# The dummy products on PE in the block behind the experts: 29 to none

## The chip, the cores and the metric

The kernel runs on all eight cores of one Trainium2 chip, two dies of four cores each. Each core has a matrix engine (PE, also TensorE), a vector engine (DVE), a scalar engine (ACT), GpSimd (POOL) and SyncE (SP), which issues transfers. Each engine works off its own queue in order, and they wait for each other through semaphores. The cores share nothing in this kernel. The time is the device time of the slowest core, in microseconds (us).

## What is computed

The model has two layers with modulated norms. The work is a sequence of 2 x 1024 tokens of 128 features. Layer 0 is windowed attention and a mixture of experts; layer 1 is a bidirectional Mamba2 block and a feed-forward block in which only 4 of 16 slices of the hidden layer count for each token. The change lies in layer 1:

```python
h = _layernorm(x, axis=-1) * (1 + ca) + sa
x = x + ga * _L1_attn_ref(h, ...)      # rms norm, projections, causal conv of 4 taps, silu, scan, gated rms norm
h = _layernorm(x, axis=-1) * (1 + cb) + sb
x = x + gb * _L1_ffn_ref(h, ...)

# _L1_ffn_ref
prob = jax.nn.softmax(xf @ w_router + b_router, axis=-1)
_, idx = jax.lax.top_k(prob, TOP_K)
mask = (idx[:, :, None] == jnp.arange(N_BLOCKS)[None, None, :]).any(axis=1)
h = jax.nn.relu(jnp.einsum('nd,ebd->neb', xf, w1b) + b1b[None])
y = jnp.einsum('neb,ebd,ne->nd', h, w2b, mask) + b2
```

## The kernel before

Each core owns 256 tokens of one sequence and computes a window of 264 (4 more on each side). Everything is held with the 128 features on the partitions and the tokens as columns. The stages follow each other: attention, a norm, the experts (`window_moe`), and then `window_tail`, the block behind the experts, with all of layer 1 in it. `window_tail` is one block with one program per engine. There is no scheduler: the order on each engine is the order in which the code is written, and waits are written by hand.

On PE the block runs like this. The centring product (L2733) and two small products of weights (L2735) come first. Then follows a norm: `mean_squares` (L2720) makes the mean square of each token with products of one column, ACT takes the root, DVE the reciprocal, and `over_features` (L2728) spreads it over the features again. Beside it L2744 multiplies weights. A second norm follows in the same way. Then come the products for the time step (L2754), and the 48 instructions of the convolution (L2768) with two pairs for the gate (L2763). The scan is replaced by its last term, as the decay leaves nothing of the carry; a flag is computed that says if this holds.

What follows are the token scalars: products of one or two columns (L2775, L2776, L2780, L2787) that sum over features, short DVE steps on 8 numbers per partition, a root on ACT, and L2794, which spreads the result. L2799 and L2802 project the outcome. A third norm (L2807, L2812) leads to the feed-forward block: router logits (L2820), hidden layer (L2823), and on DVE the softmax and the choice of 4 of 16 (L2996 to L3007). The mask is transposed (L2827), copied by ACT, spread by L2832, multiplied into the hidden layer by DVE (L3012), and L2835 makes the output.

Between these products stand calls `pad(k)`. Each issues `TAIL_FILL[k]` products of a zero tile `g.still`, 512 columns of bf16, into the bank `tail_spare`, whose contents nobody reads at that time. The helper is `fill` (L1775). `pad(11)` stands ahead of the transposes of the mask and `pad(10)` behind them; the others stand in the order of their numbers. A product of PE in fp32 shows as two instructions in the profile.

```python
TAIL_FILL = (1, 1, 2, 1, 2, 4, 3, 4, 2, 2, 1, 6)

def pad(k):
    fill(nc, g, spare[:, :], TAIL_FILL[k])
```

Of the kernel before, what the change touches and what calls it, by code (L numbers as in the profile page):

```python
# [1771 lines left out]
def fill(nc, g, bank, times):  # L1772

    for _ in range(times):
        nc.tensor.matmul(bank, g.still[:, 0:P], g.still[:, 0:BANK], start=True, stop=True, skip_group_check=True)  # L1775
# [837 lines left out]
    return f, [(dst, src, f.s_load) for dst, src in pairs]  # L2613


TAIL_FILL = (1, 1, 2, 1, 2, 4, 3, 4, 2, 2, 1, 6)


def window_tail(nc, g, w, m, f, out):
# [6 lines left out]
    with ExitStack() as ctx:  # L2626
# [86 lines left out]
        def _(pe):  # L2713
            def pad(k):
                fill(nc, g, spare[:, :], TAIL_FILL[k])

# [473 lines left out]
```

## Time and profile before

| | us |
|---|---|
| median of three runs | 220.9 |
| the three runs | 218.12, 220.9, 234.89 |
| the profiled execution | 219.66 |
| its span on the slowest core (core 2) | 217.7 |
| spans of the eight cores | 213.9 to 217.7 |
| PE busy on core 2 | 182.6 (84%) |
| DVE busy on core 2 | 111.1 (51%) |
| ACT busy on core 2 | 92.3 (42%) |
| POOL busy on core 2 | 74.9 (34%) |

The span runs from the first to the last instruction of a core. The time of a run also holds what lies around it. The profile was taken on all cores; where no core is named, a row is of core 2. A granted clock of 1.00 is the full TensorE clock of 2.4 GHz and 0.50 is 1.2 GHz. Engines overlap, so that busy shares say little by themselves; what counts is the chain of steps that ended last. In it "issue" is time in which an engine waited for nothing that the profile shows.

### The profile page before, as it was taken

What the parts mean: (1) busy time and instruction counts of PE and PEld (TensorE: products, weight loads), DVE (VectorE), ACT (ScalarE), POOL (GpSimd) and SP (SyncE); (2) the same over time, 40 slices, a digit from 0 to 9 for tenths busy, and PEclk for the clock granted to TensorE, in tenths of its full rate; (3) what the DMA queues carried; (4) which work ended last, traced back from release to release, by engine and by line L of the source; (5) the groups of instructions that cost most, each with busy time, mean ns of one, the idle gap of its engine ahead of it and who ended that gap; (6) DMA issues with size and microseconds to landing.
All of it is one profiled execution on the core that took longest, in us unless ns stands there. A gap on an engine that the chain in (4) does not pass through costs nothing. (4 is left out here: it accounts for less than half of the span.)

```text
span 217.7 us, 3749 instructions; the slowest of 8 cores (213.9 to 217.7 us)
## 1 busy us (share of the span) xinstructions
PE 182.6 (84%) x1304; PEld 145.2 (67%) x1304; DVE 111.1 (51%) x370; ACT 92.3 (42%) x235; POOL 74.9 (34%) x111
## 2 busy tenths in 40 slices
PE   0365999999996989878675999999999989999950
PEld 0143468885874867753664999999998657877530
DVE  6122156558898144403785365566656545523530
ACT  2321421116757165634871355555552055842400
POOL 0000223556799812100393355555557020000000
PEclk9999996558999555899996799999999999877886
DMA  4895799800000000000998000000000000000000
GB/s 110 257 280 104 169 312 291 220 1 0 3 6 0 3 0 0 5 0 11 408 313 282 0 2 3 2 0 0 3 0 3 0 2 0 5 0 0 0 3 30
DMA packets 6042, 15.38 MB, mean 71 GB/s; under 512 B 2755, under 2 KB 4035, under 8 KB 5507
## 3 DMA queue, kind: packets, MB, share of 16 engines
q1 hardware_dynamic: 6019, 15.10, 23.5%
q8 instruction: 11, 0.18, 0.3%
q14 instruction: 12, 0.10, 0.1%
HBM read 14.97 MB, written 0.13 MB: 69 GB/s over the span
## 5 line engine op out<-in xcount | busy, mean ns | idle before, releaser
L2523 DVE TENSOR_TENSOR own_TP<-own_TP,own_rb_ps 128x264 f32<-128x264 f32 x44 | 18.9, 429 | 22.6 <-PE own_rb_ps L2549 22.6
L2428 ACT ACTIVATE own_SG<-own_g_ps 128x264 f32<-128x264 f32 x46 | 18.1, 392 | 24.8 <-PE own_g_ps L2362 24.8
L2439 POOL TENSOR_TENSOR own_eWL<-own_W_late,own_eWH 128x256 fp32r<-128x256 f32 x28 | 20.7, 740 | 15.6 <-ACT own_eWH L2419 15.6
L2360 PE MATMUL own_g_ps<-own_Hh,own_eWH 128*128 128x264 f32 x46 | 21.4, 466 | 2.1 <-ACT own_SG L2428 1.5
L2106 PEld LDWEIGHTS own_qk_bank<-own_wU,own_wqk 128*128 128x128 f32 x96 | 16.1, 250 | 6.6 <-issue 5.3
L2106 PE MATMUL own_qk_bank<-own_wU,own_wqk 128*128 128x128 f32 (+1 forms) x96 | 18.1, 337 | 1.6 <-PEq L1871 1.0
L2297 ACT ACTIVATE own_PR<-own_s_bank,own_NM 128x80 f32<-128x80 f32 x48 | 11.7, 326 | 14.6 <-DVE own_NM L2194 14.6
L2556 PE MATMUL own_acc<-own_TP,own_W_late 128*128 128x264 f32 x56 | 17.6, 401 | 0.0
L2529 DVE TENSOR_TENSOR own_TP<-own_SG,own_u_ps 128x264 f32<-128x264 f32 x38 | 16.0, 422 | 1.9 <-PE own_u_ps L2362 1.9
L2225 POOL TENSOR_TENSOR own_S<-own_S,own_cs 128x256 f32<-128x256 f32 x16 | 13.6, 853 | 9.2 <-DVE own_S L2179 9.2
L2178 DVE TENSOR_TENSOR own_T<-own_qk_bank,own_cs 128x256 f32<-128x256 f32 (+1 forms) x24 | 9.0, 377 | 13.3 <-PE own_qk_bank L2106 13.0
L2549 PE MATMUL own_rb_ps<-own_RT,own_esel 128*128 128x264 f32 x44 | 14.2, 322 | 0.0
L2362 PE MATMUL own_u_ps<-own_Hl,own_eWH 128*128 128x264 f32 x46 | 13.4, 292 | 0.0
L2361 PE MATMUL own_g_ps<-own_Hh,own_eWL 128*128 128x264 f32 x46 | 13.4, 292 | 0.0
L2360 PE MATMUL own_u_ps<-own_Hh,own_eWH 128*128 128x264 f32 x46 | 13.4, 290 | 0.0
L2361 PE MATMUL own_u_ps<-own_Hh,own_eWL 128*128 128x264 f32 x46 | 13.3, 290 | 0.0
L2362 PE MATMUL own_g_ps<-own_Hl,own_eWH 128*128 128x264 f32 x46 | 13.3, 289 | 0.0
L2069 PE MATMUL own_s_bank<-own_K,own_Q 64*64 64x80 f32 (+1 forms) x192 | 12.8, 295 | 0.0
L2069 PEld LDWEIGHTS own_s_bank<-own_K,own_Q 64*64 64x64 f32 (+1 forms) x192 | 10.0, 154 | 3.4 <-issue 2.8
L2269 ACT ACTIVATE own_PT<-own_pt_bank 80x512 f32<-80x512 f32 x12 | 7.0, 592 | 12.1 <-PE own_pt_bank L2081 12.0
L2360 PEld LDWEIGHTS own_g_ps<-own_Hh,own_eWH 128*128 128x128 f32 x46 | 9.1, 198 | 4.4 <-issue 2.6
L2556 PE MATMUL own_acc<-own_TP,own_eW 128*128 128x264 f32 x36 | 11.9, 414 | 0.0
(286 smaller groups left out, 411.0 us busy)
## 6 DMA issues: line engine op xcount, KB each, us to landing
own_W_late<-in_wm SPq DMA_DIRECT2D x1, 3840.0 KB, 18.2
own_eW<-in_wm SPq DMA_DIRECT2D x2, 768.0 KB, 7.8
own_eW<-in_wm SPq DMA_DIRECT2D x1, 1536.0 KB, 13.7
own_W_late<-in_wm SPq DMA_DIRECT2D x1, 1536.0 KB, 6.0
own_wqk<-in_wqk SPq DMA_DIRECT2D x1, 1024.0 KB, 7.3
own_wmod<-in_wmod SPq DMA_DIRECT2D x2, 384.0 KB, 8.4
own_wc<-in_cws SPq DMA_DIRECT2D x1, 768.0 KB
own_wv<-in_wv SPq DMA_DIRECT2D x1, 512.0 KB, 10.7
```

The source lines that it names most:

```text
L2069: mm = nc.tensor.matmul(s_bank[SEG * s:SEG * s + rows(n), u % 2, j * KEYS:(j + 1) * KEYS], Q[DH * odd:DH * (odd + 1), par, QG * hh + j, ro ...
L2106: mm = nc.tensor.matmul(qk_bank[:, i % 2, h, 0:width(n, i)], a.wqk[:, 2 * i + h, :], queries(n, w.U) if is_query(i) else tokens(n), start= ...
L2225: nc.gpsimd.tensor_tensor(S[:, i % TURNS, :, at], S[:, i % TURNS, :, at], turn_at(n, i, 1), ALU.mult).then_inc(s_sin, 1)
L2360: nc.tensor.matmul(out, high, moving_high, start=start, stop=False, skip_group_check=True)
L2361: nc.tensor.matmul(out, low, moving_high, start=False, stop=False, skip_group_check=True)
L2362: return nc.tensor.matmul(out, high, moving_low, start=False, stop=stop, skip_group_check=True)
L2428: nc.scalar.activation(SG[:, c % 2, :], g_ps[:, c % 2, :], ACT.Silu).then_inc(s_silu, 1)
L2439: nc.gpsimd.tensor_tensor(e.WL[:, c % SPLIT_SLOTS, :, :], loaded(c, slice(0, 2)), e.WH[:, c % SPLIT_SLOTS, :, :], ALU.subtract).then_inc(e ...
L2523: nc.vector.tensor_tensor(TP[:, k % RING, :], TP[:, k % RING, :], rb_ps[:, k % 2, :], ALU.mult).then_inc(s_hh, 1)
L2529: nc.vector.tensor_tensor(TP[:, c % RING, :], SG[:, c % 2, :], u_ps[:, c % 2, :], ALU.mult).then_inc(s_t, 1)
L2549: nc.tensor.matmul(rb_ps[:, c % 2, :], e.sel[:, k * P:(k + 1) * P], RT[:, :], start=True, stop=True).then_inc(s_rb, 1)
L2556: nc.tensor.matmul(acc[:, 0:n], loaded(c, 2), TP[:, c % RING, :], start=c == 0, stop=c == CHUNKS - 1, skip_group_check=True).then_inc(s_do ...
```

## The change

All twelve numbers of `TAIL_FILL` become zero, so that `pad` issues nothing.

```diff
-TAIL_FILL = (1, 1, 2, 1, 2, 4, 3, 4, 2, 2, 1, 6)
+TAIL_FILL = (0,) * 12
```

29 products of 128x512 bf16 are gone from PE's queue. The queues of DVE, ACT, POOL and SP are the same, and so are all waits.

PE's queue at the start of the block, first norm (`still` is the zero tile, `wX` the window, `w2SQ` the squares, `w2R` the reciprocal roots):

```order
-L1775 MATMUL own_tail_spare<-own_still 128x512
 L2733 MATMUL own_tail<-own_wX,center 128x264
 L2735 MATMUL own_tail<-own_wp,own_op 128x128 x2
-L1775 MATMUL own_tail_spare<-own_still 128x512
 L2720 MATMUL own_tail_small<-mean_col,own_w2SQ 88x1 x3
-L1775 MATMUL own_tail_spare<-own_still 128x512 x2
 L2728 MATMUL own_tail<-ident,own_w2R 128x88 x3
 L2744 MATMUL own_tail<-ident,own_ZTG 128x128
```

The dummies ahead of L2733, L2720 and L2728 are gone, and the real products keep their order.

PE's queue in the token scalars (`BC` is the product of the two projections of the state, `XZ` the gated input, `WT` the factor of each token and head):

```order
 L2780 MATMUL own_tail<-ones,own_BC 128x1 x4
-L1775 MATMUL own_tail_spare<-own_still 128x512 x3
 L2787 MATMUL own_tail_small<-own_half,own_XZ 128x2 x4
-L1775 MATMUL own_tail_spare<-own_still 128x512 x4
 L2794 MATMUL own_tail_spare<-ident,own_WT 64x128 x4
 L2794 MATMUL own_tail<-ident,own_WT 64x128 x4
```

L2787 now stands right behind L2780, and L2794 right behind L2787.

PE's queue in the routing (`w3XN` is the third norm's result, `MK` the mask of each token, `MKT` its transpose, `HR` the hidden layer):

```order
-L1775 MATMUL own_tail_spare<-own_still 128x512 x2
 L2820 MATMUL own_tail<-own_wra,own_w3XN 128x16 x2
 L2823 MATMUL own_tail<-own_w3XN,own_w1a 128x256 x4
-L1775 MATMUL own_tail_spare<-own_still 128x512 x6
 L2827 MATMUL own_tail_small<-own_fidentb,own_MK 16x128 x2
-L1775 MATMUL own_tail_spare<-own_still 128x512
 L2832 MATMUL own_tail<-own_MKT,own_fsel 128x256
 L2835 MATMUL own_tail<-own_HR,own_w 128x256 x4
```

The transposes L2827 now stand right behind the hidden layer L2823, and L2832 right behind the transposes.

## Rows read from the trace of the kernel before

**Rows 1.** Page, part 2: busy tenths of PE and granted clock in 40 slices

```profile
PE   0365999999996989878675999999999989999950
...
PEclk9999996558999555899996799999999999877886
```

**Rows 2.** Spans and mean granted clock of the cores

```profile
core 0: 213.9 us, clock 0.938
core 1: 216.0 us, clock 0.886
core 2: 217.7 us, clock 0.871
...
core 4: 215.7 us, clock 0.939
```

**Rows 3.** Table by stretch, core 2: engines' busy us (instructions), PEclk, DMA

```profile
174.70:183.10 8.40, 7.91 (x55) 5.23 (x55) 3.74 (x12) 4.80 (x9) 1.50 (x5) 1.00 0.00 1
```

**Rows 4.** Chain that ended last, core 2: start us, us, what

```profile
177.72 0.90 PE own_tail L2728 x6
...
180.97 0.90 PE own_tail L2728 x6
...
183.13 5.60 PE own_tail L2768 x48
...
192.28 0.81 PE own_tail_spare L1775 x3
...
208.32 2.40 PE own_tail L2835 x8
```

**Rows 5.** Timeline, core 2: start us, us, engine, line, what, idle before

```profile
195.08 0.17 DVE L2961 TENSOR_TENSOR own_WT<-own_S_tok,own_oR 128x8 f32<-128x8 f32 x1
...
195.54 1.12 PE L2794 MATMUL own_tail_spare<-ident,own_WT 128*64 128x128 f32 x8
...
205.66 0.18 DVE L3007 TENSOR_SCALAR own_MK<-own_fPR 128x32 bf16<-128x32 f32 x1
...
206.69 0.30 PE L2827 MATMUL own_tail_small<-own_fidentb,own_MK 128*16 128x128 bf16 x2
```

**Rows 6.** Timeline, core 0, the same places

```profile
191.62 0.59 PE L1775 MATMUL own_tail_spare<-own_still 128*128 128x512 bf16 x2
...
192.05 0.95 PE L2787 MATMUL own_tail_small<-own_half,own_XZ 128*128 128x2 f32 x8
...
194.27 0.66 PE L2794 MATMUL own_tail_spare<-ident,own_WT 128*64 128x128 f32 x8 [0.38 <-DVE own_WT L2961]
...
202.94 0.18 DVE L3007 TENSOR_SCALAR own_MK<-own_fPR 128x32 bf16<-128x32 f32 x1
...
203.29 0.28 PE L2827 MATMUL own_tail_small<-own_fidentb,own_MK 128*16 128x128 bf16 x2
...
206.99 0.48 DVE L3015 SCALAR_TENSOR_TENSOR own_XO<-own_tail,mod,own_XO 128x256 f32<-128x256 f32 x1 [1.17 <-PE own_tail L2835]
```

**Rows 7.** Timeline, core 1, the same places

```profile
193.12 0.95 PE L2787 MATMUL own_tail_small<-own_half,own_XZ 128*128 128x2 f32 x8
...
195.49 1.12 PE L2794 MATMUL own_tail_spare<-ident,own_WT 128*64 128x128 f32 x8
...
209.09 0.48 DVE L3015 SCALAR_TENSOR_TENSOR own_XO<-own_tail,mod,own_XO 128x256 f32<-128x256 f32 x1 [1.18 <-PE own_tail L2835]
```

**Rows 8.** Table by stretch, core 1, before and in a low clock

```profile
191.00:194.20 3.20, 3.20 (x28) 2.81 (x28) 1.12 (x6) 2.12 (x4) 0.00 (x0) 1.00 0.00 0
194.20:197.60 3.40, 3.40 (x21) 1.98 (x20) 1.30 (x8) 0.30 (x1) 0.00 (x0) 0.50 0.00 0
```

**Rows 9.** Timeline, core 0, products of L2124

```profile
94.33 2.02 PE L2124 MATMUL own_v_bank<-own_OT,own_wo 128*128 128x128 f32 x16 [0.74 <-issue]
```

**Rows 10.** Timeline, core 1, products of L2124

```profile
94.97 3.53 PE L2124 MATMUL own_v_bank<-own_OT,own_wo 128*128 128x128 f32 x16 [0.74 <-issue]
```

**Rows 11.** Table by stretch, core 0, in the experts

```profile
112.40:115.80 3.40, 0.69 (x6) 0.48 (x4) 3.16 (x10) 1.33 (x5) 3.27 (x5) 0.99 0.97 316
115.80:122.60 6.80, 5.72 (x23) 5.31 (x24) 2.50 (x8) 1.78 (x5) 1.45 (x2) 0.50 0.41 133
```

## Prediction

> **What bounds the kernel now.** I read the clock line of the page first. It gives the TensorE clock granted in each fortieth of the span: near full before slice 34, then eights and sevens while PE is busy at nine tenths [rows 1]. The spans of the cores come next: 213.9 to 217.7 us, and the slowest (core 2) is one of those whose mean clock is low [rows 2]. The table by stage shows the block behind the experts beginning at about 174.7 us, and its norm part running at clock 1.00 [rows 3]. The chain of work that ended last shows that PE is on the path nearly all the way from there: two short spreads of 0.90 us, the convolution products (L2768) at 5.60 us, 0.81 us of dummies ahead of L2787, and the last products (L2835) at 2.40 us [rows 4]. So the block is a chain of small steps in which PE is either the step itself or waits for a vector or scalar step. Three places matter below: the norm part (174.8 to 183 us), the token scalars (190 to 197 us), and the routing (203 to 208 us).
>
> **What the change takes away.** 29 products of 512 columns: 11 in the norm part (pads 0 to 5), 7 around L2787 (pads 6 and 7), 4 around the last norm (pads 8 and 9), 7 around the transposes of the mask (pads 11 and 10). Nothing reads what they write, and nothing else moves. Their cost is only what they hold up:
> - Pad 6 stands between two ready products. On core 2 it is 0.81 us of the chain [rows 4]; on core 0 at full clock two of its three products have records, from 191.62 us, and L2787 starts at 192.05 us [rows 6]: 0.43 us for two, so 0.6 us for three. All of it comes back, since the table load beside it on ACT ends early enough.
> - Pad 11 is six products ahead of the transposes that wait for the mask. On core 2 the mask ends at 205.66 + 0.18 = 205.84 us and the transposes start at 206.69 us [rows 5]; a step otherwise follows its releaser by about 0.05 us, so 0.80 us comes back. On core 0 it is 203.29 against 203.12 us [rows 6]: 0.12 us.
> - Pad 7: on core 2 the scalars end at 195.08 + 0.17 us and L2794 starts at 195.54 us [rows 5], 0.24 us back; nothing at full clock.
> - The other nine pads end before the step that they stand ahead of is released, or within 0.1 us of it. They are hidden by the ACT and DVE steps of the norms; I take 0.1 us for all.
>
> The gain is 0.6 + 0.12 = 0.7 us (0.75 with the small rest) on a core at full clock, and 0.81 + 0.80 + 0.24 + 0.1 = 2.0 us on core 2.
>
> **What it may cost.** No row shows the block without dummies, so this term is bounded from both sides. The low side is nothing: the clock stays as it is. For the high side, the rows show where the clock falls today. On core 1 it was full from 191.0 to 194.2 us and 0.50 (that is 1.2 of 2.4 GHz) from 194.2 to 197.6 us. In the stretch before the fall PE was busy for all 3.20 us, but with 28 products, most of one or two columns and some of them dummies [rows 8]. Core 0 passed the same place at full clock (its L2794 took 0.66 us [rows 6], that of core 1 1.12 us [rows 7]), so it is a close thing today. With the seven dummies of that place gone PE does less there, and I expect the fall on all cores. The norm part is alike: 55 instructions in 8.4 us [rows 3], eleven of them dummies, and both bursts of statistics move one column each. I expect a fall there too, on most cores, reaching into L2768.
>
> The price of a low clock comes from these rows:
> - Dense products: the same 16 products of L2124 took 2.02 us on core 0 [rows 9] and 3.53 us on core 1 [rows 10], a factor of 1.75. A microsecond of dense work at the low clock thus loses 0.43 us.
> - The token scalars: from the start of L2787 to the start of the last L3015 core 0 needs 206.99 - 192.05 = 14.94 us [rows 6], core 1 209.09 - 193.12 = 15.97 us [rows 7]. One low stretch there costs 1.03 us; L2794 alone goes from 0.66 to 1.12 us.
> - How long it stays low: 3.4 us on core 1 [rows 8], 6.8 us on core 0 after a pause in the experts [rows 11].
>
> With one low stretch of 3.4 us in each place: in the norm part PE is about half of the chain, some 3.5 us (twice 0.90 us, and bursts like them), so 0.75 x 3.5 / 2 = 1.3 us; in L2768, where PE is all of the chain, 3.4 x 0.43 = 1.46 us; in the token scalars 1.03 us; in the routing and L2835, up to 1.46 us, of which I take 1.2 us because part of that stretch waits for DVE. The sum is 5.0 us, the upper end of the mechanism if every stretch is single. The bound above it is a stretch of 6.8 us in one place, 1.46 us more.
>
> The Trainium skill (TensorE: Matmul & The Clock Gate, Part 1) says that the throttled state is the default and that activity releases it. The trace agrees in direction: the low clock of core 1 comes behind the products of one and two columns, not behind L2768.
>
> **The sum.** Core 4 ends at 215.7 us, and its mean clock is that of core 0 [rows 2], which kept it in the block: 215.7 + 4.99 - 0.75 = 219.9 us. Core 1 (216.0 us) already pays the 1.03 us: 216.0 + 3.96 - 0.9 = 219.1 us. Core 2 (217.7 us) pays 1.3 + 1.46 in the norm part and L2768, about 0.7 in the routing since it is at 0.81 there, and gets 2.0 back: 219.2 us. The three land together near 219.5 us. The metric is the slowest of eight, and the places of the falls differ from core to core, so I let one core have a double stretch: 219.9 + 1.46 = 221.4 us. The profiled execution took 219.66 us for a span of 217.7 us, so 1.96 us lie around the span: 223.4 us. Its own time is 0.6% below the median of the three runs, 220.9 us, and 0.7% above the fastest, 218.12 us.
>
> **Rivals.**
> - *A, the forecast (chance 0.58):* the clock falls in the norm part and again later, 221.5 to 227 us, likeliest 223.4 us.
> - *B (0.22):* it falls anew in one place only, the token scalars or the routing, and L2768 runs at full clock. Then 1.0 to 2.5 us are lost, 0.75 to 2.0 us come back: 218.7 to 221.5 us. For it: at 174.7 us PE comes from the dense experts at full clock, and L2768 is dense too, so that the thin part lies between two thick ones.
> - *C, the other side (0.10):* the clock falls nowhere new, the gain alone is left: 217.66 to 219.0 us. It decides if the real products of the norm part and the scalars hold the clock by themselves. For it: core 0 passed the token scalars at full clock; with the dummies gone PE has many short pauses but none as long as that which came before core 0's fall in the experts, where PE was busy for 0.69 of 3.40 us [rows 11]. Against it: core 1's fall without any pause [rows 8]. The skill's rule for the case (same page, Why this matters for your kernels) is that the clock drops after long idle gaps between bursts, and this block would have none. By that rule alone the time would be C's.
> - *D (0.10):* once low, it stays low through L2768 and most of the block. L2768 then loses 0.75 x 5.6 = 4.2 us, and L2823 and L2835 1.4 us each: 227 to 233 us. Against it: L2768 is dense, and core 0's clock came back at 122.6 us in the midst of dense products [rows 11].
>
> **How the numbers follow.** Two per cent, about what a measurement of this kernel can tell from no change, is 4.4 us, which puts the bound between 222.5 us (from 218.12) and 225.3 us (from the median). About three quarters of A (0.44) lie above it, and all of D (0.10): slower 0.54. The rest of A, B and 0.06 of C make same, 0.42. Faster by over 2% would need 4.4 us, more than twice what the rows show the dummies to cost: 0.04, the rest of C. The range takes in A, nearly all of B and the low end of D, 219.0 to 228 us; A alone is 221.5 to 227 us.
>
> **What would show it.** Right: a granted clock of 0.5 on most cores between 177 and 187 us, L2768 taking 6.5 to 7.5 us where it took 5.60 on core 2; a second low stretch near 193 to 199 us on the cores that had none; L2835 at over 3 us on some; and, whatever the clock does, L2787 starting right after L2780 and the transposes within 0.1 us of the mask. Wrong: L2768 at 5.6 us or less on all cores, which leaves B or C; or the low clock held to the end of the block, which is D.

## The result and the profile after

| | before | changed |
|---|---|---|
| median of the runs (us) | 220.81 | 226.75 |
| lowest and highest (us) | 218.12, 234.89 | 225.53, 227.21 |
| ratio to before, 95% interval | | 1.032 (1.025 to 1.039) |
| profiled execution (us) | 219.66 | 227.21 |
| its slowest core's span (us) | 217.7 | 225.1 |

The changed kernel is 3.2% slower. The run of 234.89 us was disturbed and the comparison leaves it out. Two rows of the page, busy tenths of PE and granted clock in 40 slices:

```profile
PE   0165899999996989878648999999999698979860
...
PEclk9999999999999555999995899999999955876655
```

Against [rows 1] slices 33 and 34 have gone from 9 to 5, and the last three from 8, 8, 6 to 6, 5, 5. The mean clock fell with it on cores 0 and 1 [rows 2], from 0.938 and 0.886; on core 2, which had been granted 0.81 for much of the block, it stayed:

```profile
core 0: 221.3 us, clock 0.886
core 1: 225.1 us, clock 0.808
core 2: 225.1 us, clock 0.869
```

The chain that ended last on core 2, in the form of [rows 4]:

```profile
180.04 1.58 PE own_tail L2728 x6
...
184.70 1.59 PE own_tail L2728 x6
...
186.94 1.02 PE own_tail_small L2754 x4
187.96 7.98 PE own_tail L2768 x48
...
198.02 0.88 PE own_tail L2780 x8
198.90 0.91 PE own_tail_small L2787 x8
...
214.39 3.80 PE own_tail L2835 x8
```

L2728 takes 1.58 us where it took 0.90, and L2768 7.98 us where it took 5.60. Pad 6 is gone: L2787 follows L2780 without a gap. L2835 takes 3.80 us where it took 2.40. The table by stretch on core 2 (us, busy time of PE, PEld, DVE, ACT and POOL with instructions, then PEclk) says why:

```profile
176.30:179.50 3.20, 1.76 (x13) 1.14 (x12) 1.42 (x4) 2.19 (x4) 1.50 (x5) 1.00 0.01 3
179.50:193.20 13.70, 11.93 (x56) 10.57 (x58) 5.96 (x24) 6.44 (x11) 0.00 (x0) 0.50 0.00 1
193.20:200.00 6.80, 6.60 (x58) 5.80 (x54) 2.12 (x8) 4.26 (x9) 0.00 (x0) 1.00 0.01 2
200.00:206.80 6.80, 5.74 (x26) 4.70 (x27) 2.59 (x17) 0.68 (x2) 0.00 (x0) 0.50 0.00 0
206.80:210.20 3.40, 2.36 (x16) 2.03 (x17) 1.35 (x6) 1.54 (x2) 0.00 (x0) 0.99 0.00 0
210.20:218.00 7.80, 6.71 (x17) 4.02 (x16) 3.22 (x16) 2.24 (x6) 0.00 (x0) 0.50 0.00 0
```

The clock falls at 179.5 us, in the first norm, and stays at 0.50 for 13.7 us. It is low again from 200.0 to 206.8 us, and from 210.2 us to the end of the work. PE had been busy for 1.76 of the 3.20 us before the first fall. The places of [rows 5] and [rows 6], on core 2:

```profile
201.06 1.12 PE L2794 MATMUL own_tail_spare<-ident,own_WT 128*64 128x128 f32 x8 [1.26 <-DVE own_WT L2961]
...
212.34 0.18 DVE L3007 TENSOR_SCALAR own_MK<-own_fPR 128x32 bf16<-128x32 f32 x1
...
212.58 0.38 PE L2827 MATMUL own_tail_small<-own_fidentb,own_MK 128*16 128x128 bf16 x2
...
214.39 3.78 PE L2835 MATMUL own_tail<-own_HR,own_w 128*128 128x256 f32 x8 [0.57 <-DVE own_HR L3012]
```

The steps that waited for dummies are faster, as predicted: the transposes start 0.06 us after the mask (212.34 + 0.18 against 212.58 us). But what was full speed is not: L2794 takes 1.12 us where core 0 took 0.66 before.

Since the cores do not start together, I give the block's own time in us, from the end of the experts' last step (L2531) to the end of L3015, split at four places. Core 0 before, whose clock was full through the block, stands beside core 2 after:

| from the end of L2531 to | before, core 0 | changed, core 2 | added since the row above |
|---|---|---|---|
| start of L2768 | 8.53 | 11.03 | 2.50 |
| end of L2763 | 14.42 | 19.52 | 2.60 |
| end of L2802 | 22.86 | 29.89 | 1.93 |
| start of L2835 | 30.29 | 37.53 | 0.21 |
| end of L3015 | 32.88 | 41.92 | 1.80 |

The block is 9.04 us longer. The slowest core of the profiled execution before (core 2) needed 36.78 us for it, since its clock was granted at 0.81 from 187.4 us on, with 3.4 us at 0.50 in between. Against that core the loss is 5.1 us. The other 2.3 of the 7.4 us between the spans, 225.1 and 217.7, lie ahead of the block, whose code is the same (it began at 174.5 us on core 2 before and at 176.9 us now). All later times of the block are counted in the same way.

### The profile page after: what moved, and what is told of

Same layout as the page of the kernel before. It is cut to its first block and busy times, and to the rows that moved or that the text cites. A ratio compares the mean times of both kernels' runs of the same rounds, so it can differ in the third digit from the quotient of the medians.

```text
span 225.1 us, 3691 instructions; the slowest of 8 cores (220.1 to 225.1 us)
## 1 busy us (share of the span) xinstructions
PE 184.7 (82%) x1275; PEld 150.4 (67%) x1275; DVE 110.9 (49%) x370; ACT 92.3 (41%) x235; POOL 74.8 (33%) x111
## 5 line engine op out<-in xcount | busy, mean ns | idle before, releaser
L2106 PEld LDWEIGHTS own_qk_bank<-own_wU,own_wqk 128*128 128x128 f32 x96 | 17.5, 272 | 5.9 <-issue 5.3
L2106 PE MATMUL own_qk_bank<-own_wU,own_wqk 128*128 128x128 f32 (+1 forms) x96 | 19.3, 357 | 1.1 <-PEq L1871 1.0
L2225 POOL TENSOR_TENSOR own_S<-own_S,own_cs 128x256 f32<-128x256 f32 x16 | 13.6, 852 | 9.7 <-DVE own_S L2179 9.7
L2269 ACT ACTIVATE own_PT<-own_pt_bank 80x512 f32<-80x512 f32 x12 | 7.0, 591 | 12.1 <-PE own_pt_bank L2081 12.1
## 6 DMA issues: line engine op xcount, KB each, us to landing
own_eW<-in_wm SPq DMA_DIRECT2D x1, 1536.0 KB, 13.6
```

Of the source, the lines that this page charges most:

```text
L2106: mm = nc.tensor.matmul(qk_bank[:, i % 2, h, 0:width(n, i)], a.wqk[:, 2 * i + h, :], queries(n, w.U) if is_query(i) else tokens(n), start= ...
L2225: nc.gpsimd.tensor_tensor(S[:, i % TURNS, :, at], S[:, i % TURNS, :, at], turn_at(n, i, 1), ALU.mult).then_inc(s_sin, 1)
```

## The experiments

The theory: the dummies hold the granted clock, and the loss is the low clock behind the places where they are gone. The rivals: the loss comes from the later places alone; it is an order or overlap in the queue and no clock; the dummies of the later places are pure cost; only idle gaps matter, not what PE's products carry. All kernels differ from before in the table or in `pad` alone. The expectations number the theories; each says what its theory is.

### Which place: the norm part alone, and all but it

```diff
-TAIL_FILL = (1, 1, 2, 1, 2, 4, 3, 4, 2, 2, 1, 6)
+TAIL_FILL = (1, 1, 2, 1, 2, 4, 0, 0, 0, 0, 0, 0)   # dummies in the norm part only
+TAIL_FILL = (0, 0, 0, 0, 0, 0, 3, 4, 2, 2, 1, 6)   # none in the norm part
```

Norm part only:

> Only the 11 dummies of the norm part stay (pads 0 to 5); the other 18 are gone. Theory 1 (the dummies hold the granted clock, each group for the stretch behind it): the clock stays at 1.00 through the norm part, L2768 takes 5.4 to 5.6 us as before instead of 8.0, and the 5 us that the changed kernel lost by the end of L2768 are back. The later falls stay: about 2 us more than before from the end of L2768 to the end of L2802, L2835 at 3.8 us on some cores. Ratio to before 1.005 to 1.015. Theory 2 (the loss comes from the later places alone): ratio 1.03 as in the changed kernel. Theory 3 (a lost overlap in the queue, not the clock): L2768 changes without a change of the granted clock.

None in the norm part:

> Only the 11 dummies of the norm part are gone; the 18 later ones stay. Theory 1: the clock falls at about 177 to 179.6 us and comes back at about 190 to 193 us, L2768 takes 7.8 to 8.0 us, and the block up to the end of L2763 is 5.0 us longer than before; behind it as before, with L2835 at 2.0 us. Ratio 1.02 to 1.025. Theory 2 (the loss comes from the later places alone): ratio 1.00.

With the norm part's dummies alone the ratio is 0.999 (0.995 to 1.003); without them it is 1.021 (1.012 to 1.030). Chain of the first kernel, core 0:

```profile
179.06 0.90 PE own_tail L2728 x6
...
184.48 5.39 PE own_tail L2768 x48
```

Chain of the second, core 1:

```profile
178.85 1.58 PE own_tail L2728 x6
...
186.76 7.64 PE own_tail L2768 x48
```

The eleven dummies of the norm part decide. On all eight cores of the first kernel L2768 starts 8.53 to 8.54 us into the block, as before; on seven of the second it starts at 11.0 to 11.3 us. So the rival that the later places alone do it falls. My expectation of 1.005 to 1.015 for the first was too high. Its later falls are there (L2835 took 3.0 to 3.8 us on four cores), but its slowest core is one that was also granted 0.81 (core 0, 36.01 us for the block, where core 2 before needed 36.78), and it gets the time of pads 6 and 11 back. The later dummies are not worthless for that: the four cores without 0.81 needed 33.7 to 36.9 us, where such cores needed 32.9 to 34.1 us before. In the second kernel the time behind L2763 was not as before, as I had expected: with all its dummies there, the clock fell in the token scalars on all eight cores, for 3.4 or 6.8 us, where four had fallen before.

### The scalars and the mask

```diff
-TAIL_FILL = (1, 1, 2, 1, 2, 4, 3, 4, 2, 2, 1, 6)
+TAIL_FILL = (1, 1, 2, 1, 2, 4, 0, 0, 2, 2, 1, 6)   # none around L2787
+TAIL_FILL = (1, 1, 2, 1, 2, 4, 3, 4, 2, 2, 0, 0)   # none around the mask
```

None around L2787:

> Only the 7 dummies around L2787 (pads 6 and 7) are gone. Theory 1: a low stretch between 193 and 200 us on all cores instead of four of eight; 0.6 us come back before L2787, and 1.0 to 1.7 us are lost behind it. Ratio 1.000 to 1.005 where the slowest core already had the fall before, since then only the gain is left (down to 0.997). Theory 4 (the dummies of this place are pure cost): ratio 0.997 and no new fall.

None around the mask:

> Only the 7 dummies around the mask (pads 11 and 10) are gone. Theory 1: the clock is low during L2835 on part of the cores, which then takes 3.8 us instead of 2.0, with 0.1 us back at the transposes. Ratio 1.00 to 1.01, by where the falls come on the slowest core. Theory 4 (the dummies of this place are pure cost): L2835 stays at 2.0 us on all cores, ratio 1.00 or 0.1 us below.

Ratios: 0.997 (0.994 to 1.001) and 0.998 (0.995 to 1.0004), neither told from no change. The clock did what theory 1 says in both. Without the dummies around L2787 all eight cores have a low stretch of 3.4 or 6.8 us there, where four had one before; core 4:

```profile
192.70:196.10 3.40, 2.14 (x26) 2.05 (x28) 1.41 (x10) 1.48 (x2) 0.00 (x0) 1.00 0.00 0
196.10:199.50 3.40, 3.40 (x13) 2.54 (x10) 1.77 (x11) 0.38 (x1) 0.00 (x0) 0.50 0.00 0
```

Without the dummies around the mask L2835 is slow on seven of eight cores. Timeline, core 2:

```profile
204.77 0.18 DVE L3007 TENSOR_SCALAR own_MK<-own_fPR 128x32 bf16<-128x32 f32 x1
...
205.01 0.28 PE L2827 MATMUL own_tail_small<-own_fidentb,own_MK 128*16 128x128 bf16 x2 [1.12 <-DVE own_MK L3007]
...
206.60 3.68 PE L2835 MATMUL own_tail<-own_HR,own_w 128*128 128x256 f32 x8 [0.57 <-DVE own_HR L3012]
```

The seven cores need 34.2 to 34.5 us for the block, against 32.8 us on core 4, where L2835 is at full clock. In both kernels the slowest core shows no net loss: the loss falls on cores that ended earlier before, or is offset by what comes back. "Pure cost" is refuted by the falls, but what these dummies are worth to the time is below what was measured.

### Twice as many, and dummies that carry nothing

```diff
-TAIL_FILL = (1, 1, 2, 1, 2, 4, 3, 4, 2, 2, 1, 6)
+TAIL_FILL = (2, 2, 4, 2, 4, 8, 6, 8, 4, 4, 2, 12)
```

> Twice the dummies everywhere (58). Theory 1: the granted clock stays at 1.00 on all cores through the block, also in the token scalars where four of eight fell before. The added products cost what they hold up: about 3 x 0.216 us at pad 6, 6 x 0.216 us at pad 11, and smaller parts at pads 5, 7, 8 and 9, some 4 us in all, against 1 us saved on the cores that fell. Ratio 1.01 to 1.02. If the clock still falls, more dummies do not hold it.

The other kernel keeps the table and makes four products of one column of each dummy:

```diff
-                fill(nc, g, spare[:, :], TAIL_FILL[k])
+                for _ in range(4 * TAIL_FILL[k]):
+                    nc.tensor.matmul(spare[:, 0:1], g.still[:, 0:P], g.still[:, 0:1], start=True, stop=True, skip_group_check=True)
```

> Each dummy of 512 columns is replaced by four of one column, so that PE's queue has work at the same places for about as long, but moves almost no data. Theory 1 (what the dummies carry holds the clock): the clock falls as in the changed kernel, L2768 takes about 8 us, ratio 1.03. Theory 5 (it is only idle gaps of PE that let it fall): the clock stays as before, L2768 takes 5.4 to 5.6 us, ratio 1.00.

Doubled: ratio 1.011 (1.003 to 1.020). The clock is full through the block on every core; the table by stretch of core 0:

```profile
174.00:212.00 38.00, 34.98 (x237) 24.87 (x237) 16.77 (x74) 17.07 (x34) 1.50 (x5) 1.00 0.02 5
```

The block takes 36.55 us on all eight cores, within 0.01 us of each other: no core falls any more, but there are 3.67 us of added products on the path, against 32.88 us for a core at full clock before. Narrow: ratio 1.032 (1.023 to 1.040), that of the changed kernel. Its table by stretch and its chain on core 1 (line numbers are one higher than before):

```profile
176.40:179.80 3.40, 2.24 (x29) 1.61 (x28) 1.43 (x4) 2.38 (x5) 1.50 (x5) 0.99 0.01 2
179.80:193.40 13.60, 12.67 (x82) 11.47 (x84) 6.06 (x24) 6.25 (x11) 0.00 (x0) 0.50 0.01 2
```

```profile
180.13 1.58 PE own_tail L2729 x6
...
188.27 7.94 PE own_tail L2769 x48
```

Its first dummies in the timeline, four instructions for one wide product before:

```profile
177.24 0.43 DVE L2898 TENSOR_TENSOR own_IDM<-ident,own_exists 88x264 f32<-88x264 f32 x1 [0.30 <-PEq L2374]
177.24 0.24 PE L2716 MATMUL own_tail_spare<-own_still 128*128 128x1 bf16 x4 [0.83 <-PEq L2374]
```

The same stretch of the block in the kernel before, core 2:

```profile
174.00:177.40 3.40, 2.43 (x17) 1.39 (x16) 1.42 (x4) 2.39 (x5) 1.50 (x5) 1.00 0.01 2
```

This settles the rival on idle gaps. In the stretch before the fall PE's longest wait was 0.8 us, the one at the entry of the block, which the kernel before has too, and the dummies stood in their places, but the clock fell at 179.8 us and stayed low for 13.6 us. PE was busy for 2.24 us of the stretch, against 2.43 us before, so that the queue was nearly as full; what differs most is what the dummies carry. That a full queue alone does not hold the clock can be read from [rows 8] too: it fell on core 1 behind 3.20 us in which PE was always busy. Dummies of other widths were not tried. The same kernel rules out an order or overlap in the queue: with 116 narrow dummies in the block in place of 29 wide ones, at the same places, the loss is that of none.

### Moved off the path

```diff
-TAIL_FILL = (1, 1, 2, 1, 2, 4, 3, 4, 2, 2, 1, 6)
+TAIL_FILL = (1, 1, 2, 1, 2, 3, 0, 6, 2, 2, 1, 5)
```

> The dummies that stand on the path are moved to where PE waits anyway: pad 6 from 3 to 0, pad 7 from 4 to 6, pad 11 from 6 to 5, pad 5 from 4 to 3; 26 in all. Theory 1: L2787 starts 0.6 us earlier, the granted clock is that of before (four or fewer cores fall in the token scalars), and the block is 0.6 to 0.7 us shorter: ratio 0.997. If pad 6 mattered for the clock, more cores fall and the ratio is 1.00 or above.

The three cores whose clock stayed full (0, 1 and 6) need 32.2 us for the block instead of 32.9, as expected. Timeline, core 0:

```profile
192.26 1.03 PE L2787 MATMUL own_tail_small<-own_half,own_XZ 128*128 128x2 f32 x8
...
207.18 0.48 DVE L3015 SCALAR_TENSOR_TENSOR own_XO<-own_tail,mod,own_XO 128x256 f32<-128x256 f32 x1 [1.17 <-PE own_tail L2835]
```

From L2787 to L3015 it is 14.92 us, against 14.94 us in [rows 6]; the 0.6 us came back ahead of L2787. The ratio is 1.001 (0.995 to 1.008), so that it was not shown to beat the kernel before. Four cores of its profile were granted 0.81 and needed 36.2 to 36.3 us; the slowest core is one of them, and this hides the 0.7 us.

### Which of the norm part's dummies

```diff
-TAIL_FILL = (1, 1, 2, 1, 2, 4, 3, 4, 2, 2, 1, 6)
+TAIL_FILL = (1, 1, 2, 0, 0, 0, 3, 4, 2, 2, 1, 6)   # the first norm's four
+TAIL_FILL = (0, 0, 0, 1, 2, 4, 3, 4, 2, 2, 1, 6)   # the second norm's seven
+TAIL_FILL = (0, 0, 0, 0, 0, 4, 3, 4, 2, 2, 1, 6)   # the four ahead of L2754
```

The first norm's four:

> Of the norm part's dummies only the four of its first norm stay (pads 0 to 2); pads 3 to 5 are gone, the later ones stay. Theory 1: the clock holds through the first norm and falls in the second or at the start of L2768, later than without any (there it fell at 2.5 to 5 us of the block), so the low stretch covers less of the norm and as much or more of L2768. L2768 6.5 to 8 us on most cores, 2 to 4 us lost by the end of L2763 on the slowest, ratio 1.01 to 1.02. Theory 6 (the first fall decides all, and the first norm's dummies alone prevent it): L2768 at 5.45 us, ratio 1.00.

The second norm's seven:

> Of the norm part's dummies only the seven of its second norm stay (pads 3 to 5); pads 0 to 2 are gone, the later ones stay. Theory 1: the clock falls on most cores during the first norm, at 2 to 5 us of the block, and the seven dummies bring it back sooner than at 16 us; L2768 takes 5.5 to 7 us, 1.5 to 3 us lost by the end of L2763, ratio 1.005 to 1.015. Theory 6 (once low, it stays low through L2768 whatever stands ahead of it): L2768 at 8 us, 5 us lost, ratio 1.02.

The four ahead of L2754:

> Of the norm part's dummies only the four right ahead of L2754 and L2768 stay (pad 5); pads 0 to 4 are gone, the later ones stay. Theory 1: fall as without any in the first norm, back to full earlier in L2768 than at 16 us of the block, 3 to 5 us lost by the end of L2763, ratio 1.015 to 1.02. If four dummies in a place where PE waits anyway were enough, the loss would be under 1 us.

| dummies kept in the norm part | ratio | L2768 starts at (us) | end of L2763 (us) |
|---|---|---|---|
| none (18 later ones stay) | 1.021 (1.012 to 1.030) | 10.0 to 11.3 | 18.6 to 19.5 |
| four, pads 0 to 2 | 1.008 (1.002 to 1.013) | 8.5 to 8.9 | 16.1 to 17.7 |
| seven, pads 3 to 5 | 1.032 (1.023 to 1.040) | 10.7 to 12.1 | 16.7 to 20.2 |
| four, pad 5 | 1.030 (1.018 to 1.041) | 10.7 to 11.7 | 18.8 to 19.9 |

Pads 0 to 2 carry the clock through both norms. It then falls at 8.0 to 9.7 us of the block, just ahead of L2768 or in it, for 3.4 us on seven cores and 6.8 us on core 2, as theory 1 says (its ratio, 1.01 to 1.02, was a little too high); table by stretch, core 0:

```profile
175.10:184.50 9.40, 7.41 (x54) 5.64 (x56) 4.24 (x15) 4.96 (x10) 1.50 (x5) 1.00 0.00 1
184.50:187.90 3.40, 3.40 (x20) 2.77 (x18) 2.23 (x11) 3.34 (x6) 0.00 (x0) 0.50 0.01 2
```

The later seven do not replace them, and they lengthen the way to L2768. The clock has fallen before they run, and at the low clock they no longer fit the waits that hid them. Chain of that kernel, core 1:

```profile
183.12 0.43 PE own_tail_spare L1775
...
184.28 0.88 PE own_tail_spare L1775 x2
185.16 1.27 PE own_tail L2728 x6
186.43 1.71 PE own_tail_spare L1775 x4
...
188.78 7.57 PE own_tail L2768 x48
```

The four of pad 5 take 1.71 us there and lie on the path. Before they took 0.86 us and cost nothing, since L2768 starts 8.53 us into the block with them and, on five cores of the kernel that keeps pads 0 to 2, without them. On four cores of the kernel with seven, L2768 starts at 12.1 us, 1.1 us later than on most cores of the kernel with none, and about half of that is left at the end of L2763. Whether the time itself is worse than with none is not shown. The ratios read higher, but their intervals overlap, and each goes by runs of the kernel before taken beside it, with a median of 221.32 us for the kernel with none and 220.33 us for these two; the medians of the three kernels themselves are 225.8, 226.31 and 225.87 us. On two cores with the seven (0 and 6) the clock did come back at 184.2 and 184.5 us and L2768 took 5.46 us, but the slowest core decides. Both ratios are above what I had expected under either theory; for the seven, theory 6 (1.02) was nearer than theory 1.

## Why the prediction came out as it did

- **What the change takes away** held as far as the rows show it. The transposes follow the mask at 0.06 us, L2787 follows L2780, and the gain is 0.6 us at pad 6 and 0.1 us at pad 11 on full-clock cores.
- **Where the clock falls** held: in the norm part into L2768, in the scalars, and around the last products. The norm part was the weakest argument of the three, since no core had fallen there, and it turned out to be the only place whose dummies, taken away alone, changed the time measurably. Whether the later 18 add the rest, from 1.021 to 1.032, is open: the intervals overlap, the ratios go by different runs of the kernel before, and without the 18 alone nothing was lost (0.999).
- **How long it stays low** is the term that was mis-sized. I took 3.4 us a place and 6.8 us for one core. The first low stretch was 10.2 us on core 4 of the changed kernel and 13.7 us on the others. I had taken L2768 for dense work that brings the clock back at once, as in [rows 11]; it ran for about 5 us at the low clock before the rise. The same rows held the warning, since PE was busy there for 5.72 of 6.80 us while the clock was still low. So the norm part cost 2.5 us and not 1.3, L2768 with its gate products 2.6 us and not 1.46. L2768 itself took 7.6 to 8.1 us, above the 6.5 to 7.5 us of the forecast.
- **The scalars** were priced from one low stretch of 3.4 us, 1.03 us. There it was 6.8 us, and the part cost 1.93 us with the 0.6 us gain in it, so 2.5 us.
- **L2835** I took at 1.2 us; on four of eight cores it was 1.8 us, on the others nothing.
- **The sum** was 4.99 - 0.75 = 4.2 us for a core that had no fall before; measured in the block, 9.04 us. The time came out nearer, 226.75 against 223.4 us, because the forecast had allowed one core a double stretch of 1.46 us on top: 9.04 - 4.24 - 1.46 = 3.3 us are left. That 226.75 us is inside the range is in part luck, since the terms add up to less than half of what was measured. Between the slowest cores the spans grew by 7.4 us and not by more, since the slowest core before had already lost 3.9 us (36.78 against 32.88 us) to the granted 0.81 and a low stretch of 3.4 us. Cores 1 and 5, with such a low stretch alone, needed 33.91 and 34.06 us, so that I estimate some 2.8 us for the 0.81.
- **Rival D** (low through most of the block) was underrated at 0.10: the clock was low for about 29 of the 42 us on core 2, with two returns, though what L2768 lost was 2.5 us (7.98 us, against 5.46 us on core 0 before) and not the 4.2 us given for D. **Rival C** and the rule it leaned on, that the clock drops after long idle gaps, fail here: PE's longest wait before the first fall was 0.8 us, and the kernel with narrow dummies lost as much as the one with none. **Rival B** is refuted by L2768 at 7.6 to 8.1 us on all cores.

## What to carry to other kernels

Dummy products are not waste to be cleared away: price them by the granted clock of what comes behind them, and test them place by place, since here the eleven of one place, kept alone, took the loss from 3.2% to nothing that could be measured, and four of them, beside the 18 later ones, from 2.1% to 0.8%. Put them ahead of the first thin part, while the clock is still full; the seven and the four that ran behind the fall lengthened the way to L2768 on most cores, and the time was not shown to be better than with none. A queue that is never idle for long is not enough: one-column products did not hold the clock where the 512-column ones did.

## What was not expected of the hardware

- A low stretch can reach far into the dense work behind it: L2768 ran at 1.2 GHz for 4.4 to 5.3 us before the rise on the eight cores of the changed kernel.
- The dummies multiply a tile of zeros, and they held the clock all the same: with them it was full through the norm part on all eight cores, without them it fell at 2.1 to 4.7 us of the block.
- Before the change, two cores were granted 0.81 from within L2768 on. Table by stretch, core 2 of the kernel before:

```profile
183.10:187.40 4.30, 4.30 (x41) 3.88 (x42) 2.80 (x14) 3.56 (x6) 0.00 (x0) 1.00 0.01 2
187.40:194.10 6.70, 6.70 (x48) 5.60 (x45) 2.46 (x9) 4.41 (x10) 0.00 (x0) 0.81 0.01 2
194.20:197.60 3.40, 3.40 (x21) 1.96 (x19) 1.22 (x8) 0.30 (x1) 0.00 (x0) 0.50 0.00 0
```

  Such a stretch on several cores was in four of the six profiles in which every core entered L2768 at full clock and kept 0.81 or more in it (before, norm part only, none around L2787, moved), and in none of the profiles of the other six kernels. The Trainium skill (TensorE: Matmul & The Clock Gate, Part 1) has a current limit of 13/16 of the clock that takes the whole die once three of its cores run dense products. The level agrees (0.81). The extent does not always: all four cores of one die had it in two profiles (norm part only, none around L2787), but before only cores 2 and 3 had it, while cores 0 and 1 of the same die were never at 0.81, and with the dummies moved it was on cores 2 to 5, two of each die. That the dummies trigger it wasn't tested, and neither was how much of the measured 3.2% it hides.
